# Routing of the fifth block packed, two scatters ahead of a normalisation, an own bank for the sixth block's ranks

**Profile.** One profiled execution on the slowest core, in us unless ns is written; L12 is line 12 of the kernel. 1 busy time (PEld: TensorE's weight loads), 2 busy tenths in 40 slices (PEclk: granted clock), 3 DMA queues, 4 the chain that ended last, 5 costly groups with the idle time before them and its releaser, 6 DMA issues.

```text
span 521.3 us, 10673 instructions
## 1 busy us (share of the span) xinstructions
PE 478.3 (92%) x3566; PEld 441.9 (85%) x3588; DVE 351.9 (68%) x864; ACT 295.3 (57%) x747; POOL 189.6 (36%) x257
## 2 busy tenths in 40 slices
PE   4899999999999886399999999999999999999991
PEld 3677888887878764399899999999999999999991
DVE  5697888889797997648776764675844858534340
ACT  5877878687778771427564643565633737324140
POOL 7527546686867576500303030112022030310302
PEclk9999999999999997589999999999999999999997
DMA  5999232414233511172757460465532464200111
GB/s 163 258 221 263 61 42 63 98 47 83 60 65 82 195 51 62 52 265 82 233 175 189 139 183 10 82 220 100 211 59 29 129 190 131 31 11 11 15 16 20
DMA packets 41650, 57.34 MB, mean 110 GB/s; under 512 B 3721, under 2 KB 38576, under 8 KB 39552
## 3 DMA queue, kind: packets, MB, share of 16 engines
q1 hardware_dynamic: 35008, 48.49, 31.9%
q0 software_dynamic: 6144, 8.07, 9.2%
q10 hardware_dynamic: 448, 0.14, 0.2%
HBM read 36.24 MB, written 16.72 MB: 102 GB/s over the span
## 4 chain that ended last, share of the span: by engine, by line
PE 56%; DVE 2%; issue 1%; DMA 0%; POOL 0%; another core or an unknown queue 0%; ACT 0%; DVEq 0%; POOLq 0%
PE bank L1487 18%; PE bank L1489 17%; PE bank L1488 17%; PE bank L1481 2%; PE bank L1415 1%; DMA expert_rows<-xr,slotu 0%; PE bank L1281 0%; POOL out_tokens L549 0%; PE bank L1273 0%; DVE xr L843 0%; DVE ysc L1183 0%; DVE xr L841 0%; DVE topi L884 0%; PE bank L1466 0%
## 5 line engine op out<-in xcount | busy, mean ns | idle before, releaser
L549 POOL DMA_INDIRECT out_tokens<-ysc,rows x32 | 49.8, 1558 | 243.9 <-DVE ysc L1183 237.3
L1487 PE MATMUL bank<-bXh,wh 128*128 128x384 f32 (+1 forms) x384 | 121.9, 318 | 1.5 <-issue 1.2
L1489 PE MATMUL bank<-bXh,wl 128*128 128x384 f32 (+1 forms) x384 | 121.8, 317 | 0.0
L1488 PE MATMUL bank<-bXl,wh 128*128 128x384 f32 (+1 forms) x384 | 121.8, 317 | 0.0
L762 ACT ACTIVATE sil<-bank 128x384 f32<-128x384 f32 (+1 forms) x96 | 43.8, 456 | 126.6 <-PE bank L1489 126.5
L1162 DVE TENSOR_TENSOR hF<-sil,bank 128x384 f32<-128x384 f32 (+1 forms) x96 | 49.0, 510 | 76.2 <-ACT sil L762 74.0
L633 ACT ACTIVATE p<-bank,nm 128x128 f32<-128x128 f32 x256 | 73.7, 384 | 25.1 <-DVE nm L942 25.0
L1487 PE MATMUL bank<-wh,hH 128*128 128x256 f32 x256 | 73.8, 288 | 0.3 <-DVE ysc L1183 0.3
L1488 PEld LDWEIGHTS bank<-bXl,wh 128*128 128x128 f32 x384 | 72.7, 189 | 1.3 <-issue 1.3
L1487 PEld LDWEIGHTS bank<-bXh,wh 128*128 128x128 f32 x384 | 72.7, 189 | 0.5 <-issue 0.5
L1489 PEld LDWEIGHTS bank<-bXh,wl 128*128 128x128 f32 x384 | 72.6, 189 | 0.0
(11 more groups left out here) (144 smaller groups left out, 815.9 us busy)
## 6 DMA issues: line engine op xcount, KB each, us to landing
stage<-in_w12T SPq DMA_DIRECT2D x16, 1024.0 KB
stage<-in_w3T SPq DMA_DIRECT2D x8, 1024.0 KB
expert_rows<-padrow SPq DMA_DIRECT2D x8, 662.5 KB, 8.9
rows<-expert_rows SPq DMA_DIRECT2D x7, 662.5 KB, 4.2
kM<-k SPq DMA_DIRECT2D x62, 64.0 KB, 2.4
cT<-in_ctxT SPq DMA_DIRECT2D x8, 256.0 KB, 3.3
out_tokens<-x_all SPq DMA_DIRECT2D x8, 256.0 KB
x_all<-in_x SPq DMA_DIRECT2D x2, 640.0 KB, 5.6
```

The lines of the kernel that those rows point to most:

```text
L549: pool.indirect_dma_start(out=out, out_offset=bass.IndirectOffsetOnAxis(rows[par][:, c, D + E:ROW].bitcast(U32), 0), in_=ysc[par][:, c, :] ...
L1487: nc.tensor.matmul(out_ap, ah, bh, start=start, stop=False)
L1488: nc.tensor.matmul(out_ap, ah, bl, start=False, stop=False)
L1489: return nc.tensor.matmul(out_ap, al, bh, start=False, stop=stop)
```

**Old kernel.**

| what | value |
|---|---|
| median of three runs | 523.56 us |
| time of the profiled execution | 523.19 us |
| its span in the profile | 521.3 us |
| PE, DVE, ACT, POOL busy | 92%, 68%, 57%, 36% of the span |
| granted TensorE clock, 210 to 220 us | 0.50 |
| granted TensorE clock, 225 us on | 1.00 |
| TensorE busy, 200 to 210 us | 5.78 us of 10 |
| TensorE busy, 215 to 220 us | 0.59 us of 5 |
| chain that ended last, by line | L1487 18%, L1489 17%, L1488 17%, L1481 2%, L1415 1% |

**Reference program.**

```python
x = x + tanh(g_xattn) * sliding_window_attention(layernorm(x), ctx)   # 16 heads of 16
xn = layernorm(x) * gamma + beta
probs = softmax(clip(xn @ Wr.T))                     # 8 experts
top_p, top_i = top_k(probs, 2)
rank = position of each (token, choice) within its expert, in token order
buf[expert, rank] = xn[token]                        # up to 640 rows an expert
y = (silu(buf @ W1.T) * (buf @ W2.T)) @ W3.T         # for each expert, inner width 1024
out[token] += top_p * y[expert, rank]
x = x + tanh(g_ffn) * out
```

**Patch.** Where `nxt` is false, that is in the turns of block 7, the routing of block 5 is placed differently. On VectorE its choice of experts moves from turn 6 to turns 4 and 5, and its slots move from the end of turn 7 to just behind the score maxima of that turn. On TensorE its ranks move to just behind the scores of turn 7. On GpSimd two of its four scatters move ahead of the second sequence's normalisation of block 6; the other two stay behind it. In the straight code the ranks of block 6 use bank `S[1]` in place of `Xo`, and their part over earlier blocks is issued ahead of the output transposition. VectorE normalises the first sequence of block 7 before the probabilities and slots of block 6. The 22 idle transposes become 12 ahead of the wait for the scatters and 18 behind it.

```diff
--- before.py
+++ after.py
@@ -483,12 +483,17 @@
                     normalize2(n - 1, 1 - par, 0, reuse)
                 if nxt2:
                     normalize_inputs(n + 2)
+                if prev2 and not nxt:
+                    token_numbers(n - 2, par)
+                    rows_known(n - 2)
+                    for j in range(SB):
+                        scatter(par, 0, j)
                 if prev1:
                     norm2(n - 1, 1)
                     normalize2(n - 1, 1 - par, 1, reuse)
                 if nxt:
                     values_rest(n + 1, 1 - par)
-                if prev2:
+                if prev2 and nxt:
                     token_numbers(n - 2, par)
                     rows_known(n - 2)
                     for j in range(SB):
@@ -997,10 +1002,12 @@
                         gated(n - 1, 1 - par, g // 4, Xo)
                     if g == 4 and prev2:
                         clip_logits(routed, Xo)
-                    elif g == 6 and prev2:
+                    elif g == 6 and prev2 and nxt:
                         sort_experts(routed)
                     if cur:
                         largest(G, g)
+                    if g == 7 and prev2 and not nxt:
+                        slots(routed, par, Xo)
                     if g == 3 and nxt:
                         keys_low(n + 1, Xp)
                     elif g == 5 and nxt:
@@ -1013,9 +1020,15 @@
                         guard_sum(routed)
                     if g == 4 and prev2:
                         shift_logits(routed)
+                        if not nxt:
+                            sort_experts(routed)
                     elif g == 5 and prev2:
+                        if not nxt:
+                            pick_experts(routed)
                         invert_sum(routed)
-                    elif g == 6 and prev2:
+                        if not nxt:
+                            members(routed)
+                    elif g == 6 and prev2 and nxt:
                         pick_experts(routed)
                     if g == 1 and cur and not prev1:
                         zero_keys(1, 0, 0)
@@ -1032,11 +1045,12 @@
                     if (cur and g >= 2) or (prev1 and g < 2):
                         low_probs(G - 2, g % 2)
                     if g == 6 and prev2:
-                        members(routed)
+                        if nxt:
+                            members(routed)
                         gate_columns(routed, par)
                     if g in (2, 6) and prev1:
                         stats2(n - 1, g // 4)
-                    if g == 7 and prev2:
+                    if g == 7 and prev2 and nxt:
                         slots(routed, par, Xo)
 
             def zero_keys(par, part, half):
@@ -1085,9 +1099,9 @@
             heads_scale(halves - 1, 3, None)
             shifted_logits(NSB - 2, Xo)
             choose_experts(NSB - 2)
+            normalize2(0)
             all_probs(NSB - 2, 0)
-            slots(NSB - 2, 0, Xo)
-            normalize2(0)
+            slots(NSB - 2, 0, S[1])
             gated(NSB - 1, 1, 1, Xp)
             stats2(NSB - 1, 1)
             shifted_logits(NSB - 1, S[0], 0)
@@ -1284,12 +1298,21 @@
 
             def ranks(m, bank, one=None):
 
+                ranks_ahead(m, bank, one)
+                ranks_own(m, bank, one)
+
+            def ranks_ahead(m, bank, one=None):
                 s, j0, j1 = turn_of(m, one)
                 w, first = j1 - j0, SB * m + j0
                 rk = bank[:, 0:w * E].rearrange("p (j e) -> p j e", e=E)
                 nc.tensor.matmul(rk, onesb[:, :], ebase[:, :].unsqueeze(1).to_broadcast([P, w, E]), start=True, stop=False)
                 for j in range(first):
                     nc.tensor.matmul(rk, onesb[:, :], member[:, j, :].unsqueeze(1).to_broadcast([P, w, E]), start=False, stop=False)
+
+            def ranks_own(m, bank, one=None):
+                s, j0, j1 = turn_of(m, one)
+                w, first = j1 - j0, SB * m + j0
+                rk = bank[:, 0:w * E].rearrange("p (j e) -> p j e", e=E)
                 pe.wait_ge(dve_mem, s + 1)
                 for j in range(1, w):
                     nc.tensor.matmul(rk[:, j:w, :], onesb[:, :], member[:, first:first + w - j, :], start=False, stop=False)
@@ -1353,6 +1376,9 @@
                     G = NG * n + g
                     if cur:
                         scores(G, g, n, par, not prev1 and g < 2)
+                    if g == 7 and prev2 and not nxt:
+                        pe.wait_ge(dve_x2, SB * n)
+                        ranks(n - 2, Xo)
                     if (cur and g >= 2) or (prev1 and g < 2):
                         prob_columns(G - 2, g % 2, not prev1 and g < 4)
 
@@ -1448,13 +1474,15 @@
             x2_columns(NSB - 2, 0, Xo)
             weigh_values(G - 1, NG - 1, NSB - 1, 1, False)
             logits(NSB - 2, Xo)
+            ranks_ahead(NSB - 2, S[1])
             pe.wait_ge(dve_x2, first + 1)
             output_columns(second, Xp)
-            pe.wait_ge(dve_lg, NSB - 1)
-            ranks(NSB - 2, Xo)
+            ranks_own(NSB - 2, S[1])
             project_out(second, Xp)
             for one, bk in ((0, S[0]), (1, S[1])):
                 pe.wait_ge(act_exp, G - 1 + one)
+                if one > 0:
+                    pe.wait_ge(dve_rk, R_SLOT * (NSB - 2) + 3)
                 x2_columns(NSB - 1, 1, bk, one)
                 logits(NSB - 1, bk, one)
                 pe.wait_ge(dve_lg, NSB + one)
@@ -1488,9 +1516,10 @@
                 nc.tensor.matmul(out_ap, ah, bl, start=False, stop=False)
                 return nc.tensor.matmul(out_ap, al, bh, start=False, stop=stop)
 
+            keep_running(O[0], 12)
             for s in range(2):
                 pe.wait_ge(scattered[s], 16 * K * SEQS // 2)
-            keep_running(O[0], 22)
+            keep_running(O[0], 18)
             for a in range(2):
                 rows_columns(0, 0, 1, a)
             keep_running(O[0], 10)
```

**Outcome.** New time over old: 1.0096, so slower.

The changed kernel takes 528.95 us (median; 528.78 to 529.20) against 523.83 us for the kernel before in the same runs. The ratio is 1.0096, with a 95% interval of 1.0076 to 1.0116: about 5.1 us slower. The profiled execution took 529.2 us, with a span of 527.3 us.

A forecast was written before the change was run, and what follows sets the result against it. A chain through VectorE, GpSimd and TensorE, not TensorE alone, was taken to bound 193 to 220 us. +4.0 - 1.0 - 0.4 = +2.6, up to +1 for slow clock, taken as +2.8: 526.4 us, range 524.3 to 528.2.

The forecast's parts named there:

- The delay of block 6: On GpSimd, block 6's second normalisation waits for block 5's slots and two scatters; its transposes move 4.7 us, counted as +4.0.
- the members of block 6: After block 6's transposes: with 0.8 us of VectorE work to spare, they come at 206.4 us in place of 202.35.
- The 1 us won by normalising block 7 sooner: On VectorE, block 7's first normalisation skips waiting for probabilities and slots: 2.6 us for the first sequence, 1 us counted.
- The 0.4 us won by the split of the idle transposes: On TensorE before stage two: idle transposes end about 0.5 us behind the rows' landing; 18 in place of 22 win 0.4.
- The prediction's rival: Slots by 193.5, full 2.6 us gain, clock up sooner: about 523 us; chances given: faster 0.08, within 0.5% 0.38.
- up to 1 for the clock: At block 6's logits: its members come 1 us later still if the clock has fallen by then.

**Why the prediction had the direction and missed the size.**

**Main cause: two scatters of block 5 ahead of a normalisation of block 6.** The change moved two row scatters, and the wait for the slots that they need, in front of a normalisation on an engine that works in program order. On GpSimd the normalisation of block 6's second sequence now stands behind a wait for block 5's slots and two scatters. It started at 199.18 us in place of 193.52, and 0.96 us of that was there before the changed code began; the transposes, logits, ranks and slots of block 6 all follow it, and the last four scatters of stage one follow those. With the packed routing alone (block 5's experts, slots and ranks found earlier in the turns of block 7, all its scatters left where they were) the stretch from the clipping of block 5's logits to the last scatter is 33.09 us, as in the kernel before (33.25). With only the two scatters and their wait moved ahead as well, it is 36.86: 3.8 us longer. The times of these two kernels, 524.63 and 527.82, differ by 3.2 us, of the 5.1 that the whole change lost.

**The delay of block 6: right.** The prediction had the transposes of block 6 4.7 us late, and the trace has 4.5 (5.4 less the 0.96 us that the same code ahead of it took longer in that profile). It had the members of block 6 (its membership columns, which its ranks need) 4 us late, or 5 with the slow clock; they were 4.8 us late, since the eight logit matmuls took 1.87 us where they took 1.04 at full clock.

**The 1 us won by normalising block 7 sooner: this step failed.** The prediction said that moving that normalisation ahead of block 6's probabilities and slots wins 2.6 us for the first sequence of block 7 and some 1 us at the end. The first half came true: from the members of block 6 to the normalisation of block 7's first sequence it took 0.45 us in place of 2.78. But the slots of block 6 moved behind it, and with them four scatters that GpSimd issues one at a time. The first of these started 4.9 us late, so nothing was won there. The normalisation factor of block 7's second sequence then waited for that scatter on the same engine. The last four scatters ran back to back from 219.27 to 223.12, although the slots that the last two need were ready at 219.72. The chain through block 7 had its slots 3.1 us late; the last scatter was 4.0 us late. With the early scatters in place, the changes in the straight code behind the last block (this normalisation ahead, another bank and an earlier start for block 6's ranks) brought block 7's last slots only 0.5 us sooner behind the clipping, 33.69 us in place of 34.23, and made the stretch to the last scatter 0.4 us longer (37.26 against 36.86), not 1 us shorter. They were not run one by one. The early scatters have a purpose that the prediction didn't see: the tile that block 7's normalisation writes is read by block 5's scatters. With the scatters behind and the rest of the change left in, VectorE waited 1.71 us for them to land, and the stretch was 35.18 us, 2.1 more than with the packed routing alone. The time was 528.24 us, hardly less than the 528.95 of the whole change, since stage two was 4.0 us longer than in the kernel before: 1.6 through the longer pause told of next, 1.6 behind it with the clock at 0.50 from 262 to 264 us, and 0.8 ahead of it.

**The 0.4 us won by the split of the idle transposes: this step failed, with the wrong sign.** The prediction counted only when the transposes end. The rows' transposes did start 0.5 us sooner behind the last scatter (6.34 us in place of 6.83), as forecast. But 12 + 18 transposes are eight more than 22. At the start of the second expert, just behind a conditional branch, TensorE pauses; in the kernel before, nine matmuls run first and the pause is 1.17 us, and with the eight transposes more one matmul runs first and the pause is 2.52 us. With the split as the only change the kernel took 525.10 us against 523.59; with the split as the only part undone it took 527.42 against 528.95. Both give 1.5 us by the medians; the second gives 1.1 if each kernel is taken against the kernel before of its own rounds. In the profiles stage two is 0.9 to 1.2 us longer, with what is won at the rows' transposes already taken off. The prediction's rival, that the early idle transposes bring the clock up sooner, didn't come about in the changed kernel: the clock stayed at 0.50 until 228 us, and the 18 transposes took 4.07 us.

**The sum.** Predicted: 4.0 less 1.0 less 0.4, with up to 1 for the clock, taken as 2.8, with a range up to 528.2 us, 4.6 above the 523.56 that it started from. Measured: 4.0 at the last scatter and 0.9 in stage two in the profiles, 5.1 in the medians. The delay of block 6 was sized about right: 3.6 to 3.8 at the last scatter, where the scatters move and the straight code and the split don't. Most of the miss is the two gains that weren't there: 1.0 that became a loss of 0.4, and 0.4 that became a loss of about 1.

**Why the pause moves.** The trace calls it issue, a wait for nothing that it shows. What the runs show is its place: it ends 2.7 to 3.1 us behind the first matmul of that expert in all eight kernels, and it begins after nine matmuls in the four with 22 idle transposes and after one in the four with 30. The Trainium skill, page "Runtime: NRT & Kernel Launch", section "Instruction fetch mechanics", says that instructions are refilled in blocks of 256 and that a taken branch out of the loaded part forces a fetch before execution goes on. That fits a boundary that stays put while eight transposes are put ahead of the branch: the pause then comes eight matmuls sooner. That it is the fetch is inferred; the runs moved it only by the count.

**Left open.** The profiles reach the clipping of block 5's logits between 184.81 and 186.32 us in code that is the same up to there. In the profile after, eight matmuls at 11.59 us took 3.36 us where they took 1.96 in the kernel before. The same eight took 3.36 to 3.70 us in the three profiles that reach the clipping last (185.84 us and later), and 1.96 or 1.97 in the other five. The Trainium skill, page "TensorE: Matmul & The Clock Gate", Part 1, says that the number of slow matmuls at a kernel's start varies from run to run. The profile gives a granted clock of 1.00 there in both kernels, so it doesn't show these rows to be of that kind. The longer pause was followed by a fall of the clock to 0.50 in two profiles (both with the scatters behind the normalisation) and not in the two others with that pause; what decides it is open. Whether the packed routing costs part of the 1.2 us by which its kernel was slower than before (524.63 against 523.44) is open too: its stretch to the last scatter is as long as before, and its stage two is 0.3 us longer.

**What to carry to other kernels.**

An engine that works in order takes a new wait with everything behind it: before work is moved ahead, compare the time at which its last input exists with the start of what it now stands in front of. Here the slots existed at 195.9 us, or 194.9 with the 0.96 us taken off, and in the kernel before the normalisation had started at 193.52. Putting one chain ahead of another gains little where the other feeds a serial engine that ends last, as the slots of block 6 fed its four scatters. Filler instructions ahead of a branch are not free even in idle time: look for "issue" pauses behind the next branch, and compare their place and not only their sum.

**What the runs showed of the hardware.**

I hadn't expected that eight more transposes on TensorE, placed some 35 us ahead, lengthen a pause of 1.17 us to 2.52. Nor had I expected that idle transposes can defeat themselves, as they did in one of the four kernels with 12 and 18 of them. With the scatters put back behind the normalisation, 12 early transposes ended at about 219.9, the clock was at 1.00 from 222 us, and the 18 later ones were done in 2.16 us in place of 4.07. TensorE then idled 1.99 us and entered stage two at 0.50. The granted clock of that kernel, in the table by stretches (stretch, length; then busy time and count of TensorE's matmuls, its weight loads, VectorE, ScalarE and GpSimd; the clock, the DMA share and GB/s):

```profile
220.00:222.00 2.00, 0.00 (x0) 0.00 (x0) 0.89 (x2) 0.84 (x2) 1.08 (x2) 0.85 0.18 61
222.00:224.00 2.00, 1.64 (x15) 1.67 (x16) 2.00 (x4) 0.00 (x0) 0.00 (x0) 1.00 0.25 52
224.00:226.00 2.00, 0.52 (x5) 0.28 (x3) 2.00 (x4) 0.00 (x0) 0.00 (x0) 1.00 0.48 160
226.00:228.00 2.00, 1.50 (x11) 1.50 (x12) 0.40 (x2) 0.87 (x2) 0.00 (x0) 0.86 0.15 38
228.00:230.00 2.00, 2.00 (x10) 2.00 (x9) 0.64 (x2) 0.00 (x0) 0.00 (x0) 0.50 0.94 283
```

The clock rose while TensorE was idle, behind the busy stretch of the 12 transposes, and fell while it was busy again, behind the idle time for the rows. In the other three kernels with this split (the changed one, the split alone, and the wait ahead with the scatters behind) the clock stayed at 0.50 through the 18 transposes, and they took 4.07 us. What made the difference isn't shown; the 12 ahead took 2.80 us in the changed kernel too. A filler counted in instructions lasts about half as long once the clock is up.
